# Cross-attention and mixture-of-experts kernel: dense half as straight code, blank rows at fixed places, bias of K and V added by VectorE

### What is the reference?

```
h   = layernorm(x)
k   = ctx @ Wk.T + bk ;  v = ctx @ Wv.T + bv ;  q = h @ Wq.T + bq      # 16 heads of 16
kv  = einsum('bthd,bthe->bhde', k, v)                                 # no softmax
att = einsum('bqhd,bhde->bqhe', q, kv) / 4
x1  = x + layernorm(att + h) * gamma + beta
t   = layernorm(x1)
w   = softmax(t @ gate_w.T)        # 16 experts; the best two of each token
out = x1 + sum over the two of  w_e * relu(t @ expert_w[e].T + expert_b[e])
```

### What was edited?

- The dense half is straight code throughout: `Batch` loses its loop register, `dense_steps` its `Fori`. The 48 fills of the second bins keep their sizes and steps.
- The bias of K and V is loaded once as 120 equal rows (`kv_bias`); the seventh matmul, the split of the bias and its way through DRAM are gone. VectorE adds it while it copies `ps_kv` to `kv` (`add_kv_bias`, after `bn_stats` of `att`); ScalarE's `copy_kv` is gone.
- `scores` and `top` share one tile, so one subtraction over 18 columns gives all score differences. `onehot` compares with the integer indices; GpSimd casts the second index into the row. Two `settle` of VectorE and one of GpSimd are gone.
- Column sums: GpSimd first adds the two halves of a weight piece (`we_sum`, in its steps 1 to 8), and TensorE has one matmul instead of two.
- Blank rows stand at both ends of each region, written in step 7 by four DMAs; `pad_at`, `pads` and `fill` are gone. The table's arithmetic follows.
- `keep_warm` has 16 and 20 matmuls instead of 12 and 14. SyncE reads 4 of the first 16 registers, issues four loads, then reads the other 12; TensorE reads its first offsets ahead of the first transpositions.

```diff
-LEAD, LOOPS = 12, (NB - 4 - 12) // U
+LEAD, FILLS, FACTS = 12, 48, 8
-WARM_TABLE, WARM_LOADS, WARM_BOUNDARY = 12, 14, 36
+WARM_TABLE, WARM_LOADS, WARM_BOUNDARY = 16, 20, 36
...
-    for s in range(low, LEAD):
-        step(Batch(None, s))
-    with eng.Fori(0, LOOPS) as i:
-        for j in range(U):
-            step(Batch(i, LEAD + j))
-    for s in range(LEAD + LOOPS * U, high):
-        step(Batch(None, s))
+    for s in range(low, high):
+        step(Batch(s))
...
-            sp.dma_start(bkv_in[:], bkv.rearrange("(p n) -> p n", p=P)).then_inc(s_w[1], 16)
+            sp.dma_start(kv_bias[:], bkv.partition_broadcast(SC)).then_inc(s_w[1], 16)
...
-                    pe.wait_ge(s_kvb, 16)
...
-                pe.matmul(ps_kv[0:SC, :], ones_bf[:, 0:SC], bkv_rows[:], start=False, stop=True).then_inc(s_pkv, 1)
+                mm.then_inc(s_pkv, 1)
...
+            def add_kv_bias(b):
+                dve.wait_ge(s_pkv, b.times(1, 1))
+                if b.c >= 1:
+                    dve.wait_ge(s_pm, (b - 1).times(1, 1))
+                dve.tensor_tensor(kv[:].rearrange("p a d -> p (a d)"), ps_kv[0:SC, :], kv_bias[:],
+                                  ALU.add).then_inc(s_kv, 1)
...
-                dve.tensor_tensor(gaps[:, :, 0:E], scores[:], top[:, :, 0:1].to_broadcast([P, NT, E]), ALU.subtract)
-                dve.tensor_tensor(gaps[:, :, E], top[:, :, 1], top[:, :, 0], ALU.subtract).then_inc(s_gap, 1)
+                dve.tensor_tensor(gaps[:], scores_top[:, :, 0:E + 2], top[:, :, 0:1].to_broadcast([P, NT, E + 2]),
+                                  ALU.subtract).then_inc(s_gap, 1)
...
-                dve.tensor_copy(rows[:, b.buf(4), :, E0_COL:E1_COL + 1], top_i[:, :, 0:2]).then_inc(s_topf, 1)
...
+                    for n in pieces(s.c - 1, 1):
+                        pool.wait_ge(s_we[n], 16)
+                        if n >= 2:
+                            pool.wait_ge(s_wsum, n - 1)
+                        pool.tensor_tensor(we_sum[:, n % 2], we[:, 0, piece(n)], we[:, 1, piece(n)],
+                                           ALU.add).then_inc(s_whalf, 1)
...
+                    pool.wait_ge(s_topi, f.times(1, 1))
+                    pool.tensor_copy(r[:, :, E1_COL], top_i[:, f.buf(2), :, 1]).then_inc(s_e1, 1)
...
-                    settle(pool, s_passed[1])
...
-                for c in range(KC):
-                    mm = pe.matmul(ps_fold, minus_ones[:], we[:, c, piece(n)], start=False, stop=(c == KC - 1))
-                mm.then_inc(s_wsum, 1)
+                pe.matmul(ps_fold, minus_ones[:], we_sum[:, n % 2], start=False, stop=True).then_inc(s_wsum, 1)
...
-            fill(sp, 0, E // 2)
             for n in range(4):
                 sp.wait_ge(s_row[n], 32 * (NB // 4))
+            sp.wait_ge(s_init, 2 * 16 * (E // 4 + 2))
             sp.wait_ge(s_table, 1)
...
-                firsts = first_rows(k, i)
                 first_trip = isinstance(i, int) and i == 0
-                if first_trip:
-                    sp.wait_ge(s_padw, E * 16)
+                firsts = first_rows(k, i, V // 4 if first_trip else V)
```

More of the change, by code:

```diff
@@ L135, in table_reader, with read @@
     regs = [eng.alloc_register(f"column{column}_{n}") for n in range(V)]
-    def read(k, i):
+    def read(k, i, count=V):
         half = int(isinstance(i, int) and i * V >= P)
         row = (column * 2 + k) * 2 + half
-        eng.load(regs, table[row:row + 1, bass.ds(i * V - half * P, V)])
-        return [nc.snap(r, min_val=0, max_val=max_val) for r in regs]
+        low = V - count if count > V // 2 else 0
+        eng.load(regs[low:low + count], table[row:row + 1, bass.ds(i * V - half * P + low, count)])
+        return [nc.snap(r, min_val=0, max_val=max_val) for r in regs[low:low + count]]
     return read
@@ L362, in batch_of @@
         def batch_of(view, b):
-            if b.i is None:
-                return view[b.c]
-            return view[bass.ds(b.times(1), 1)].rearrange("o p a d -> (o p) a d")
+            return view[b.c]
         def pieces(step, each):
-            return range(min(step * each, WE_PIECES), min((step + 1) * each, WE_PIECES))
+            return range(max(0, min(step * each, WE_PIECES)), max(0, min((step + 1) * each, WE_PIECES)))
         def piece(n):
             return slice(n * E * D // WE_PIECES, (n + 1) * E * D // WE_PIECES)
[L374 to L382, removed]
-            eng.load(regs, pad_at[0:1, low:high])
-            for e, reg in zip(range(low, high), regs):
-                at = nc.snap(reg, min_val=0, max_val=SPARE - P)
-                eng.dma_start(as_runs(bins[0][bass.ds(at, P), :]),
-                              as_runs(pads[e * P:(e + 1) * P, :])).then_inc(s_padw, 16)
-            for reg in regs:
-                eng.free_register(reg)
         block = ctx.enter_context(nc.Block())
@@ L790, in step @@
                     gate(s - 2)
-            dense_steps(pe, step, 0, NB + 3)
-            close_ranks(Batch(None, NB - 1)).then_inc(s_end, 1)
+            dense_steps(step, 0, NB + 3)
+            close_ranks(Batch(NB - 1)).then_inc(s_end, 1)
             def keep_warm(bank, times):
                 for _ in range(times):
-                    pe.matmul(bank[:, 0:2 * D], ones_bf[:], bkv_rows[:], start=True, stop=True)
+                    pe.matmul(bank[:, 0:2 * D], ones_bf[:], idle[:], start=True, stop=True)
             keep_warm(ps_q[0], WARM_TABLE)
@@ L882, in copy_q @@
                 act.wait_ge(s_pq, b.times(2, dc + 1))
-                if dc == 0 and (b.i is not None or b.c >= 1):
+                if dc == 0 and (b.c >= 1):
                     act.wait_ge(s_patt, (b - 1).times(1, 1))
-                if b.i is None and b.c == 0:
+                if b.c == 0:
                     act.wait_ge(s_w[2], 32)
@@ L967, in step @@
                     context_head(s + 2)
-                for n in pieces(s.c - 3, 1) if s.i is None and s.c >= 3 else ():
+                for n in pieces(s.c - 3, 1):
                     act.wait_ge(s_fold, n + 1)
                     act.activation(we_head[:, :, piece(n)], we[:, :, piece(n)], ACT.Copy).then_inc(s_whead, 1)
-            dense_steps(act, step, -1, NB + 3)
-            fill(act, E // 2, E)
+            dense_steps(step, -1, NB + 3)
             def head_rows(k, i, j):
@@ L1204, in step @@
                     first_weights(f)
-                if f.i is None and f.c == NB - 1:
+                if f.c == NB - 1:
                     second_weights(f)
@@ L1251, in _ @@
             upto, before_e = runs[:, a], runs[:, 1 - a]
-            done(dve.tensor_scalar(sh[:, :, :, 1], sh[:, :, :, 1], -1.0, 1.0, ALU.mult, ALU.add),
-                 dve.tensor_scalar(shift[:, :, E], upto[:, :, E - 1], -float(P), float(SPARE), ALU.mult, ALU.add),
+            done(dve.tensor_scalar(shift[:, :, E], upto[:, :, E - 1], -float(P), float(SPARE), ALU.mult, ALU.add),
                  dve.tensor_tensor(before_e, upto, tiles_f[:], ALU.subtract))
```

238 lines of the change are left out of this document (108 added, 130 removed).

### What did one profiled run look like?

The page is one execution under the profiler, slowest core; times in us unless marked ns, Lnnn a source line. Parts: engine busy times, 40 slices in busy tenths (PEclk is TensorE's granted clock), DMA queues, the critical chain, the costliest instruction groups (busy, mean ns, idle before and its releaser), DMA issues.

```text
span 901.3 us, 22390 instructions
## 1 busy us (share of the span) xinstructions
PE 769.8 (85%) x5549; PEld 676.3 (75%) x5550; DVE 664.3 (74%) x2291; ACT 612.0 (68%) x1722; POOL 582.3 (65%) x704
## 2 busy tenths in 40 slices
PE   4999999999999999999975878777777899777760
PEld 3777788888888888888863867677765899776760
DVE  4788999999999999999983767676763566455540
ACT  3788889999999999999970545455552565455440
POOL 3267766666666666666662577777775577777775
PEclk9999999999999999999996899999999899999995
DMA  6425556666665666666515799989985999999942
GB/s 205 153 82 160 159 180 203 219 228 200 223 228 196 231 218 200 230 215 205 190 49 169 234 306 302 307 282 311 309 295 203 323 392 352 302 290 292 310 168 76
DMA packets 138485, 207.27 MB, mean 230 GB/s; under 512 B 39718, under 2 KB 75049, under 8 KB 138185
## 3 DMA queue, kind: packets, MB, share of 16 engines
q1 hardware_dynamic: 113740, 131.56, 46.7%
q0 software_dynamic: 24448, 74.14, 22.0%
q10 hardware_dynamic: 256, 1.08, 0.4%
HBM read 89.91 MB, written 118.97 MB: 232 GB/s over the span
## 4 chain that ended last, share of the span: by engine, by line
PE 53%; DMA 14%; issue 12%; POOL 9%; DVE 5%; SPq 4%; ACT 1%; POOLq 0%; DVEq 0%; ACTq 0%
PE ps_q L707 12%; PE ps_att L673 7%; POOL out_rows L636 6%; PE ps_mg L729 5%; DMA row_in<-bins 5%; DMA bins<-row_in,put_at 4%; PE ps_mg L695 4%; DMA out_rows<-xh,put_at 3%; PE ps_h2t L717 3%; PE ps_kv L661 3%; PE ps_kv L663 3%; PE ps_kv L662 3%; PE ps_ht L687 3%; POOL bins L636 3%; SPq L495 2%
## 5 line engine op out<-in xcount | busy, mean ns | idle before, releaser
L636 POOL DMA_INDIRECT bins<-row_in,put_at x143 | 141.5, 990 | 68.1 <-issue 38.8
L636 POOL DMA_INDIRECT out_rows<-xh,put_at x143 | 145.0, 1014 | 56.6 <-issue 38.4
L621 POOL DMA_INDIRECT bins<-rows x128 | 128.0, 1000 | 75.9 <-POOL rows L614 50.3
L707 PE MATMUL ps_q<-h_t,wq 128*128 128x256 f32 x512 | 132.3, 381 | 0.0
L579 POOL TENSOR_TENSOR c_rest<-c_sb,c_head 128x240 fp32r<-128x240 f32 x64 | 44.3, 692 | 106.2 <-DVE x L1137 102.6
L707 PEld LDWEIGHTS ps_q<-h_t,wq 128*128 128x128 f32 x512 | 92.5, 191 | 15.5 <-ACT h_t L934 0.4
L828 PE MATMUL ps_q<-we_head,row_head 128*128 x288 | 88.4, 307 | 9.7 <-DVE row_rest L1277 9.7
L1304 DVE SCALAR_TENSOR_TENSOR row_in<-row_in 128x256 f32<-128x256 f32 x144 | 63.4, 481 | 33.8 <-ACT row_in L994 32.4
L594 POOL TENSOR_TENSOR x_beta<-xh,beta_sb 128x512 f32<-128x512 f32 x64 | 81.9, 1279 | 1.2 <-DVE x L1137 1.2
L830 PE MATMUL ps_q<-we,row_head 128*128 x288 | 81.7, 284 | 0.0
L829 PE MATMUL ps_q<-we_head,row_rest 128*128 x288 | 81.6, 283 | 0.0
(11 more groups left out here) (179 smaller groups left out, 2436.4 us busy)
## 6 DMA issues: line engine op xcount, KB each, us to landing
bins<-zeros SPq DMA_DIRECT2D x48, 768.0 KB, 4.5
row_in<-bins SPq DMA_DIRECT2D x128, 260.0 KB
row_in<-bins SPq DMA_DIRECT2D x160, 132.0 KB
xh<-in_x SPq DMA_DIRECT2D x64, 256.0 KB
c_sb<-in_ctx_t SPq DMA_DIRECT2D x64, 120.0 KB
we<-in_we_t SPq DMA_DIRECT2D x8, 512.0 KB, 6.3
bins<-row_in,put_at POOLq DMA_INDIRECT x143, 4.1
out_rows<-xh,put_at POOLq DMA_INDIRECT x143, 4.5
```

The costliest lines, as they stand in the source:

```text
L621: pool.indirect_dma_start(out=bins[0], in_=r[:, t, :], out_offset=bass.IndirectOffsetOnAxis(ap=r[:, t, POS_COL:POS_COL + 1].bitcast(I32), ...
L636: pool.indirect_dma_start(out=bins[1] if k == 0 else out, in_=row_in[:, t, :] if k == 0 else y[:, t, :], out_offset=bass.IndirectOffsetOnA ...
L707: mm = pe.matmul(ps_q[dc][:, 0:S], wq[:, c, dc * P:(dc + 1) * P], h_t[:, c, :, :], start=(c == 0), stop=(c == KC - 1))
```

### How fast was the old version?

| | |
|---|---|
| time, median of 3 | 903.47 us (901.72 to 903.67) |
| profiled execution | 903.09 us, span 901.3 us |
| busy: TensorE, its weight load, VectorE, ScalarE, GpSimd | 85%, 75%, 74%, 68%, 65% of the span |
| mean granted clock | 0.963 |
| DMA | 207.27 MB, mean 230 GB/s |
| dense half, table, expert half | to about 480 us, to about 493 us, to the end |

### What was expected?

Dense half bound by TensorE at 6.73 us a step, VectorE 6% behind. Start -4.9, weight steps +3.0, 51 steps -4.0, last steps -1.2, between halves -4.7 and -1.7: -13.5 from 903.09, so 889.6 us, range 880 to 899.

### What happened to the run time?

Change in run time: -1.2%.

The median fell from 902.6 us (901.33 to 903.67, 4 executions) to **891.69 us** (890.37 to 892.87, 4 executions), a ratio of 0.9879 with the interval 0.9857 to 0.9902. The forecast was 889.6 us and the range 880 to 899. The profiled execution took 890.37 us, span 888.4 us, clock 0.966; against the profiled execution of before that is 12.7 us less.

The account below looks back on a forecast made before the run.

Parts of the forecast that it names:

- Which engine sets the step: Plain dense steps: VectorE takes over the pace from TensorE, at 6.65 us a step and over 97% busy.
- 51 steps: Dense half between attention products: steps go from 6.73 to 6.65 us, 4 us less over 51 steps.
- Lock on `onehot`: Weight steps: GpSimd's subtraction shuts out VectorE's `onehot`, which reads two SBUF operands, until 5.6 us, a 1.65 us wait.
- Weight steps: Dense steps preparing expert weights: their sum goes from 86.4 to 89.4 us, a loss of 3.0 us.
- the five forecast at 9.6: Weight steps with both GpSimd instructions, addition and subtraction: 9.6 us each, 48.0 in all.
- The one step with fold and subtraction: Weight step without GpSimd's addition: `gaps` waits from 3.06 to 4.3 us, and the step takes 9.0.
- GpSimd's chain: Weight steps: GpSimd's own work is 7.7 + 1.25 + 0.15 = 9.1 us, under the 9.6 us step.
- no lock on `onehot`: Rival for the weight steps: GpSimd's 9.1 us or less bounds them, about 83 us instead of 89.4; 883 us, chance 0.30.
- `settle`: VectorE's plain step: dropping the semaphore step ahead of the index search saves 0.10 us; the other is hidden.
- Start: Kernel start: first key-value product at 10.9 instead of 14.16 us; with steps 1 and 2, 4.9 us less (4.0 to 6.0).
- Between the halves: Dense to expert half: first load of rows 4.7 us sooner, and 1.7 us less from TensorE's clock staying at 2.4 GHz.
- The last steps: Last three dense steps, one chain through VectorE: each loses 0.4 us, 1.2 us in all.

Follow-up runs that it names:

- run 5: The changed kernel with VectorE's two semaphore increments put back as instructions of their own: 902.32 us, ratio 1.0018 against the kernel before.
- run 2: The changed kernel with the seventh key-value matmul added again, times zeros, beside VectorE's bias add: 892.23 us, ratio 0.9913 against the kernel before.
- Run 3: The changed kernel with GpSimd's weight subtraction cut into four parts, in the same step and place: 892.9 us, ratio 0.9903 against the kernel before.
- run 9: The changed kernel with twelve warming matmuls and the whole subtraction pieces moved to steps 9 to 16: 890.06 us, ratio 0.9864 against the kernel before.
- run 10: The changed kernel with twelve warming matmuls and the subtraction in quarters, one a step in steps 9 to 40: 877.49 us, ratio 0.9739 against the kernel before.

### Why was the prediction right?

**Which engine sets the step: right.** VectorE was forecast at 6.65 us a step and over 97% busy, and has 6.63 and 98.5%. The bias add, taken from its twin `att` at a pitch of 0.60, has 256.47 - 255.88 = 0.59. The two `settle` are worth 0.12 by run 5, against my 0.10 for the one in the open. Against that one forecast mark, "TensorE idle 0.1 to 0.2 us ahead of `ktv`", the plain steps show no idle time; run 2 shows the slack in another way, 0.16 us.

**51 steps: -3.5 for -4.0.** The typical step was right; two of 7.00 and 7.39 us weren't in the sum. In the one at 440.64 `gaps` takes 0.94 us under `x_beta`. Before has the like at 445.86, so I had seen it and left it out. In the other VectorE stood idle for 0.37 us at 364.4 in an issue of its own.

**Lock on `onehot`: right, and shown.** The rows of before had it only for `gaps` and `nmr`. `onehot` takes 1.78 to 1.81 us in four of the five steps with both GpSimd instructions, a wait of 1.57 to 1.60 (forecast 1.65), and 1.79 and 1.80 in the last two (a wait of 1.6, forecast 1.7); in the fifth `gaps` took 0.76 instead of 0.18. Run 3 takes it away by cutting the subtraction, run 9 moves it with the subtraction, run 10 hides it. Here a rule of the Trainium skill (SBUF — State Buffer, section "SBUF: two separate sides") held in both directions: the pair is held for a whole instruction by whoever starts first. Run 3's GpSimd instructions of 0.37 and 0.44 us beside `scaled` are the other direction.

**Weight steps: +3.0 as forecast, partly by luck.** Of the five forecast at 9.6, three are 9.48 to 9.50; the last two steps are 8.25 and 8.27 for 8.35. The two other heavy ones took 11.16 and 8.48, so that the five sum to 48.1 for 48.0. The 11.16 have a part that I hadn't: the granted clock fell to 0.50 in 54 to 56 us and 0.73 after it (windows above), after TensorE had stood idle 1.14 and 0.40 us, and at 1.2 GHz the column sums came late (1.73 us at 55.69, where a step at 2.4 GHz has 1.02). The step after it, in which the engines met in another order, gave 1.0 us back. In run 2 TensorE stood idle 0.92 and 0.40 us at that place, the clock stayed at 1.00 and the same five steps are 9.46 to 9.49, 47.4 in all, so against that run the fall cost 0.7 us net. The one step with fold and subtraction took 8.06 for 9.0, and the step of before that answers to it, which I had at about 7.7, took 6.87: both sums were too high by 0.9 us (88.5 for 89.4, 85.5 for 86.4), and only the difference came out right.

**GpSimd's chain: about right for the kernel as changed.** The price of the rival "no lock on `onehot`" rested on 9.1 us. The changed kernel has 8.7 to 9.0, and 9.6 only with the subtraction cut (run 3). Whether the rival's 883 could have been reached is not shown: the only run that takes the stall away in place lengthens this chain and gains nothing.

**`settle`: right in the plain step, missing in the weight steps.** That their absence decides which of `gaps` and the subtraction starts first was not in the sum, and it is worth 5.3 us in steps 3 to 12.

**Start: -4.5 for -4.9, the 10.9 by luck.** The product came at 10.98, but not by the way that was forecast. The weights, behind the bias load, land 1.0 us later (0.8 taken), and what the product waited for was the transposition behind `xh`, not `c_rest`. It is the same in all nine kernels that load the bias in this way: ScalarE's work on the weights begins at 7.25 to 8.13, in the three that don't at 6.38 to 6.75, and the product stands 0.76 to 0.80 us behind the transposition's start, at 10.91 to 11.75. So the 10.98 is also at the early end. The first attention product came 3.05 us sooner (17.79 for 20.84), so the 0.4 for the seventh matmul of the cold group doesn't show in it; steps 1 and 2 gave 1.5 for 1.3.

**Between the halves: right in each part but one.** From the table in place to the first load it is 0.92 us (0.9 was taken for the register read), -5.3 as forecast. Four warm matmuls cost 0.94, forecast 0.9. The last steps gave 0.2 + 0.9 = 1.1 for 1.2, but I let only 0.6 of the 0.9 through to the table, for an operation less that doesn't show. From the first load to the first scatter it is 2.1 us less, where 1.7 were forecast for the clock. The granted clock is 1.00 from 478 us on, where before it was 0.50 from 490 to 498. That this is what gave the 2.1 was argued from rows at both levels, and no run isolates it.

**The sum** of the profiled executions is -12.7 for -13.5. The median is 2.1 us above the forecast, of which 1.3 are that one execution being below the median of its kernel.

What stays open: why the clock fell in that step and not at 70 to 72 us, where TensorE was as little busy, nor in run 2. No run takes the merged `gaps` and the dropped casts by themselves, nor TensorE's early read of its offsets.

### What carries over to other kernels?

- Where two engines exclude each other, what counts isn't how much GpSimd has to do but the longest single instruction and which VectorE instruction comes while it runs. Cut it so that a piece fits beneath an instruction with an operand in PSUM, and place it where GpSimd has room; only both together paid here (13 us of 890).
- Before giving an engine work "because it is idle", add up its chain in the fullest step with its small instructions at the length they have when disturbed. With the column sums on GpSimd its chain was 8.7 to 9.0 us in a step of 9.5, cutting its subtraction in place brought it to 9.6, and neither gained anything.
- A part that leaves every pace as it is (blank rows at places known in advance, so that no copy stands between the halves) was the surest gain, 6 to 8 us.

### What did the runs show of the hardware?

- **Tenths decide microseconds.** A VectorE instruction 0.03 us ahead of GpSimd's kept its 0.18 us, and one 0.08 us behind it took 2.32 us. One `settle` of VectorE costs about 0.06 us in a plain step, and two of them moved the phase from one case to the other.
- **At a handover VectorE gets in.** With `we_sum` and the subtraction back to back on GpSimd, run 3's `gaps` (58.52, 1.19 us) ended at 59.71, 0.16 us into GpSimd's next instruction, instead of waiting for that one too; the like happened at 440.64 in the changed kernel.
- **The clock.** Over 50 to 52 us TensorE was busy 0.86 of 2 us, and the clock stood at 0.50 from 54 to 56. Over 70 to 72 us it was busy 0.84 of 2 us, and the clock stayed at 1.00. In the run with twelve warming matmuls, which is the same up to the end of the dense half, it fell at both places, and two steps took 11.2 us. So the same idle time makes a step 9.5 or 11.2 us long; the step behind the long one is 8.5 to 8.6.
- **An issue gap.** GpSimd stood 2.12 us in an issue ahead of its scatter at 438.40, once in 51 steps; the step behind it is the 7.39. Before has the like at the same place, ahead of its `gaps` at 445.86.
